# TensorE's sixteen batches of bounded attention as straight code in place of a loop over pairs

### What is the reference?

```python
q, k = x @ Wq.T, x @ Wk.T              # 16 heads of 8, 4 key heads
v = (x @ Wv.T) * sigmoid(x @ Wg.T)
q, k = rotary(rms_norm(q)) * q_gain, rotary(rms_norm(k))
a1 = causal_softmax(q1 @ k1.T / 2) @ v1   # first halves
a2 = causal_softmax(q2 @ k2.T / 2) @ v2   # second halves
y = concat(a1 - lam * a2, a1 + lam * a2) @ Wo.T
x = layernorm(x + y)
```

### Which lines change?

The bounded arm no longer calls the helper that makes a loop; it writes out all sixteen calls of the same step with constant batch numbers. Order, operations and data are the same. Waits that compared a semaphore with a value from a loop register now compare it with a constant. The general arm keeps its loop, and so do the other engines.

```diff
                 if general:
                     turn_queries(0, 0)
                     blocks_for_maximum(0, 0)
-                batches(pe, lambda b, p, half_b: attend(b, p, half_b, general), 2)
+                if general:
+                    batches(pe, lambda b, p, half_b: attend(b, p, half_b, True), 2)
+                else:
+                    for b in range(BATCH):
+                        attend(b, b % 2, b // 2, False)
```

### Where does the old version spend its time?

The page is one execution under the profiler, slowest core; times in us unless marked ns, Lnnn a source line. Parts: engine busy times, 40 slices in busy tenths (PEclk is TensorE's granted clock), DMA queues, the critical chain, the costliest instruction groups (busy, mean ns, idle before and its releaser), DMA issues.

```text
span 255.1 us, 10799 instructions
## 1 busy us (share of the span) xinstructions
PE 233.6 (92%) x4240; PEld 127.0 (50%) x4240; DVE 208.9 (82%) x793; ACT 218.1 (85%) x316; POOL 51.8 (20%) x97
## 2 busy tenths in 40 slices
PE   7478899999899999999999999898998999998980
PEld 4152555746456465565574664554733322233970
DVE  1799889999779999999999999852544887999992
ACT  3367999999779999999999999988866789776884
POOL 8310111311112211231131131110110000000672
PEclk9855999999989999999999999999999999999995
DMA  4302254253743615625435244261201556670145
GB/s 121 92 0 68 62 126 104 70 127 85 106 98 74 145 38 123 152 54 123 111 94 123 71 116 103 64 125 12 75 0 44 123 111 131 133 158 6 43 125 164
DMA packets 58224, 23.60 MB, mean 93 GB/s; under 512 B 42929, under 2 KB 56145, under 8 KB 58193
## 3 DMA queue, kind: packets, MB, share of 16 engines
q1 hardware_dynamic: 57904, 23.16, 39.8%
q10 hardware_dynamic: 288, 0.02, 0.1%
HBM read 4.96 MB, written 2.10 MB: 28 GB/s over the span
## 4 chain that ended last, share of the span: by engine, by line
PE 79%; DVE 7%; ACT 5%; issue 4%; DMA 2%; POOL 0%; ACTq 0%; DVEq 0%
PE O L644 13%; PE O L631 11%; PE S L762 9%; PE M L418 5%; PE M L679 4%; PE S L512 4%; PE S L502 4%; PE M L665 3%; PE S L557 3%; PE S L533 3%; PE O L651 3%; PE S L803 2%; DMA qk<-parts 2%; PE S L772 2%; ACT h L1029 2%
## 5 line engine op out<-in xcount | busy, mean ns | idle before, releaser
L941 ACT ACTIVATE probs_late<-S 128x1024 f32<-128x1024 f32 x64 | 62.3, 1032 | 6.1 <-PE S L533 4.7
L941 ACT ACTIVATE probs_past<-S 128x1024 f32<-128x1024 f32 x64 | 62.1, 1027 | 1.3 <-PE S L502 1.1
L631 PE MATMUL O<-probs_past,values 128*32 128x512 f32 x256 | 35.6, 628 | 2.3 <-ACT o_sb L947 1.6
L1608 POOL TENSOR_TENSOR mixed<-values,own 128x120 f32<-128x120 f32 x32 | 15.8, 514 | 91.1 <-DVE values L1240 91.1
L644 PE MATMUL O<-probs_late,mixed 128*32 128x128 f32 x512 | 27.2, 285 | 0.0
L644 PE MATMUL O<-probs_late,values 128*32 128x128 f32 x512 | 26.5, 280 | 0.0
L1480 DVE SCALAR_TENSOR_TENSOR cY<-coup,ratio,Y 128x256 f32<-128x256 f32 x48 | 21.0, 480 | 5.8 <-ACT coup L1038 5.0
L762 PE MATMUL S<-X,cn_w 128*128 128x512 f32 x48 | 25.0, 627 | 0.0
L418 PE MATMUL M<-w_proj,xT_in 128*128 128x224 f32 x64 | 17.3, 395 | 0.3 <-DMA xT_in<-in_xT 0.3
L941 ACT ACTIVATE probs_middle<-S 128x1024 f32<-128x1024 f32 x16 | 16.9, 1055 | 0.0
L644 PEld LDWEIGHTS O<-probs_late,mixed 128*32 128x32 f32 x512 | 13.1, 111 | 6.0 <-issue 3.6
(11 more groups left out here) (174 smaller groups left out, 523.9 us busy)
## 6 DMA issues: line engine op xcount, KB each, us to landing
Y<-X SPq DMA_DIRECT2D x48, 128.0 KB, 2.3
xT_in<-in_xT SPq DMA_DIRECT2D x16, 128.0 KB, 2.8
x_res<-in_x SPq DMA_DIRECT2D x16, 128.0 KB, 2.3
out<-result SPq DMA_DIRECT2D x16, 128.0 KB, 1.9
qk<-parts SPq DMA_TRANSPOSE x15, 4.2
future_in<-in_future SPq DMA_DIRECT2D x1, 176.0 KB, 3.0
w_o<-in_w_o SPq DMA_DIRECT2D x2, 64.0 KB, 2.3
cn_w<-in_cn_w SPq DMA_DIRECT2D x2, 64.0 KB, 2.6
```

The lines of the kernel that those rows point to most:

```text
L631: mm = pe.matmul(O[32 * g:32 * g + 32, :], values[p][:, 0, g, s, at:at + 32], probs_past[:, s, g, :], start=m == 0, stop=False)
L941: act.activation(dst, S[TILE_BUFFER[n]][:, :, :], ACT.Exp).then_inc(exp_done[n], 1)
L1608: last = pool.tensor_tensor(mixed[p][:, :, :, :, at:at + OUTROW].rearrange("p k g s d -> p k (g s) d"), values[p][:, t, :, :, PAD:PAD + OU ...
```

### How long did it take before?

| | |
|---|---|
| time, median of 3 runs | 256.01 us (254.19, 256.01, 257.54) |
| profiled execution, span from first to last instruction | 255.1 us (its own device time is not listed apart) |
| mean granted TensorE clock | 0.956 of full speed |
| busy: TensorE (PE), VectorE (DVE), ScalarE (ACT), GpSimd (POOL) | 233.6, 208.9, 218.1, 51.8 us |
| instructions executed | 10799 |
| instruction queues q8 and q14 | 20 and 12 packets, 0.33 and 0.09 MB |

### What happened to the run time?

New time over old: 1.0148, so slower.

The straight kernel took 259.08 us (median of 257.91 to 261.04), the kernel before 256.26 us beside it: a ratio of 1.0148, with a 95% interval of 1.0079 to 1.0218. A later comparison of the same two gave 1.0105 (1.0002 to 1.0209), an interval that only just excludes no difference. So the change makes the kernel about 1 to 1.5% slower. Medians here are of all runs; the ratios and their intervals leave out slow runs, those more than 1.5% above the fastest of the same kernel.

What follows compares the result with a forecast made beforehand. TensorE was taken to set the pace in attention. From 256.0 us, losing the loop-entry stall (2.9 us) and adding fetch stalls (0 to 2.9 us) would nearly cancel: 256.0 us, range 252.8 to 261.5 us.

Steps and rivals of the forecast that it cites:

- No gain from the jump and the counted waits: TensorE's attention loop: a batch takes 10.02 us looped or straight, so jump back and counted waits cost nothing straight code could return.
- 16 more packets on the instruction queue: Instruction queue q8: ten straight batches replacing one pass over two bodies add about 16 packets, competing with the transposes of qk.
- The stall may come from entering the loop, and then it goes: Loop's first pass: if entering the loop causes the 1.23 us stall and clock fall, 2.9 us go, giving 253.1 us.
- One stall in about six fetched batches, so one or two in ten, which adds 0 to 2.9 us: Straight attention batches: if straight code meets the stall now and then, ten batches have one or two events, adding 0 to 2.9 us.
- loss and gain nearly cancel: Whole kernel, likeliest case: added fetch stalls nearly offset the loop-entry stall saved, 256.0 us; chance within 2% was 0.66.
- 2.9 us for each event, by stall and clock: Loop's first pass: two batches took 22.94 us where 20.04 is usual, so stall with clock fall costs 2.9 us.
- The way to the other side, late fetches behind the transposes in every third batch, 261.8 us: Straight attention batches: late fetches with clock falls give three stalls for one, 261.8 us; chance of over 2% slower 0.28.

### Why was the prediction wrong?

The prediction gave 256.0 us and no difference as the likeliest case. The time measured was 259.08 us, 1.48% slower.

**The main cause.** TensorE's straight code has to be fetched for every batch, two packets of 16,384 bytes each, and some of these come late beside the transposing DMA of queries and keys or the load that follows it. In two traces of the straight kernel nine batches of 10.02 us lose 3.94 and 3.73 us, most of it in stalls that end 1.24 to 1.47 us behind such a packet. That the transposes make the difference is shown by the times: with all transposes but one replaced by small copies, the straight kernel took 254.98 us and the looped one 255.74 us: the gap of 1.0 to 1.5% is gone, though as many packets were fetched.

**No gain from the jump and the counted waits.** The prediction held that the loop costs nothing by itself, as a batch takes 10.02 us in both forms. Right: a straight batch without a stall took 10.02 us.

**16 more packets on the instruction queue.** Right: 36 in place of 20.

**The stall may come from entering the loop, and then it goes.** This branch, which carried the hope of 2.9 us, was wrong. The straight kernel stalls at the same place, 5.54 us behind the start of the projection in batch 4, where the looped one stalled 5.52 us behind it, and in both TensorE goes on 1.4 us behind the end of a packet that left during a transpose. So the gain that was to cancel the loss did not come.

**One stall in about six fetched batches, so one or two in ten, which adds 0 to 2.9 us.** This is the step that failed, and with it the forecast that loss and gain nearly cancel. It took the stalls as separate chances. They came in a run: in five batches in a row TensorE stalled (1.03, 0.49, 0.71, 0.15 and 0.14 us), and eight of nine batches took longer than 10.02 us. In the loop the run ends with the first pass, as its repeats fetch nothing. With straight code only to batch 7 and a loop behind it the kernel lost as much, 3.84 us; it took 259.95 us, 1.2% above the looped kernel, with an interval that includes no difference.

**2.9 us for each event, by stall and clock.** The sum was of one trace and too large for a stall as such. With the clock at its upper level a stall of 1.23 us cost 1.35 us; the rest of the 2.9 us was the fall of the clock behind it, which did not follow these stalls in either trace of the straight kernel. It can follow in straight code: with the same code moved by 64 matmuls that never run, the granted clock fell to 0.55 behind a stall of 1.17 us, and that batch took 2.76 us more than 10.02.

**The way to the other side, late fetches behind the transposes in every third batch, 261.8 us.** The mechanism was right, and it was the one that ruled. Its size was not: not three events of 2.9 us, but a run of small ones.

What stays open: the two traced runs of the looped kernel lost 2.88 and 4.03 us, nearly what the straight one loses. That its faster runs, which were not traced, lose less in the pass that is fetched is what their times (43 of 69 below 257.9 us, the straight kernel's lowest) suggest, and for one of 254.74 us its span leaves under 1 us by my estimate, if it reached batch 4 no earlier than the traced runs; but no trace shows such a run. Nor do the traces show what puts off the packet that TensorE first stalls for until 7.4 to 7.7 us behind the packet ahead of it, in place of 3.9, or whether the transpose does this by itself or through the load that it pushes back.

### What carries over to other kernels?

Here the loop's body was not fetched again in its repeats (no packet on the instruction queue q8 from 80 to 150 us, where the straight code had 13); unrolling the program of TensorE, which is busy for 90% of the span, turned instruction fetch into a stream that met the DMAs of each step. Before unrolling, look whether the instruction queue is silent in the loop and whether the straight parts already show stalls without a reason; if so, count on such stalls in a run, not one by one. A gap in one pair of traces can come from the start of the run and not from the change: here 1.98 of 3.2 us did.

### What was not expected of the hardware?

- Code that never runs changed the time: 64 matmuls added to the arm that is not taken moved the stalls from batches 4 to 8 to batches 9 to 12, and the kernel took 261.6 us, where the straight kernel beside it took 258.85 us.
- TensorE went on 1.24 to 1.51 us after the end of the instruction packet that began last before its stall ended, in straight and looped code alike.
- The fetches hurt the transposes as well: 5.7 us from issue to landing, where the loop had 4.2. A transpose of the straight kernel with a packet of q8, the instruction queue, inside lasted 3.7 us (65.16 to 68.87) and one of its small packets up to 1.4 us, while one of the loop without lasted 2.5 us (53.17 to 55.70). The Trainium skill, page "DMA: Bandwidth & Descriptors", section "Queues, rings and completion order", says that a DMA engine takes turns between its queues packet by packet; the packets of q8 that leave inside a transpose agree with that, while the five that leave within 0.05 us of the end of one, in batches 8 to 12, do not show such a turn.
